# Two drive products per scan unit made on GpSimd from a DMA-spread operand, with fewer zero matmuls

### What is the reference?

```python
delta = softplus(dt @ dt_w.T + dt_b)
dA  = exp(einsum('bld,dn->lbdn', delta, A))
dBu = einsum('bld,bln,bld->lbdn', delta, Bm, xc)
h   = dA * h + dBu                       # one step of the scan
y   = einsum('lbdn,bln->bld', hs, Cm) + xc * Dp
```

### What does the change do?

The drive of pairs 3 and 7 of a unit (of the last unit only pair 3), 11 of 48, no longer goes through TensorE and VectorE. The sync engine's DMA queue copies the 8 rows of du to 128 partitions in SBUF (`u_drive`, two DMAs for a pair), and GpSimd multiplies them by B in place, in its queue behind the C products of pairs 0 and 4. The scans of those pairs read `u_drive`. The spread du matmuls of those pairs go away. The zero matmuls are placed at pair 4 of units 1 to 3 (before: 1, 4 and 6), and at 0, 3, 4, 5 and 7 of units 4 and 5 (before: all). The counts of the other waits follow.

```diff
+        def pool_pairs(u):
+            return (3, 7) if u < NU - 1 else (3,)
+        def by_pool(J):
+            return J % PAIRS in pool_pairs(J // PAIRS)
+        def own(J):
+            return sum(not by_pool(k) for k in range(J))
...
+            def spread_u(u):
+                for slot, j in enumerate(pool_pairs(u)):
+                    sp.wait_ge(du_done, u + 1)
+                    at_least(sp, scanned, 2 * pair(u - 1, j) + 2)
+                    for i in range(2):
+                        k = 2 * j + i
+                        o = 32 * (k % NSTRIP) + 8 * (k // NSTRIP)
+                        sp.dma_start(u_drive[:, slot, i, :],
+                                     du[o:o + 8, u % 2, :].rearrange("p (o t) -> p o t", o=1).to_broadcast([8, NS, CH]))\
+                            .then_inc(u_in[slot], 16)
+            for u in range(NU):
+                spread_u(u)
...
                 pool.wait_ge(silu_done, u + 1)
-                at_least(pool, du_mm, 2 * pair(u - 1, 0))
+                at_least(pool, du_mm, 2 * own(pair(u - 1, 0)))
+                for slot in range(2):
+                    at_least(pool, u_in[slot], 32 * (u - 1))
...
+            def drive_product(u, slot):
+                pool.wait_ge(u_in[slot], 32 * (u + 1))
+                pool.wait_ge(b_copied, u + 1)
+                o = u_drive[:, slot, :, :]
+                g_.tensor_tensor(o, o, b_all[:, u % 2, :].rearrange("p (o t) -> p o t", o=1).to_broadcast([P, 2, CH]),
+                                 ALU.mult).then_inc(u_driven[slot], 1)
...
                 for j in range(PAIRS):
                     c_product(u, j)
+                    if j in (0, 4) and j // 4 < len(pool_pairs(u)):
+                        drive_product(u, j // 4)
...
-                light = {0: (), 1: (1, 4, 6), 2: (1, 4, 6), 3: (1, 4, 6)}
-                return j in light.get(u, (0, 1, 2, 3, 4, 5, 6, 7))
+                light = {0: (), 1: (4,), 2: (4,), 3: (4,)}
+                return j in light.get(u, (0, 3, 4, 5, 7))
...
-                        if J + 3 < END:
+                        if J + 3 < END and not by_pool(J + 3):
                             spread_du(J + 3, i)
...
-                    dve.wait_ge(drive_done, J + 1)
+                    if by_pool(J):
+                        slot = pool_pairs(u).index(j)
+                        dve.wait_ge(u_driven[slot], u + 1)
+                        driven = u_drive[:, slot, i, way]
+                    else:
+                        dve.wait_ge(drive_done, own(J) + 1)
+                        driven = drive[:, own(J) % 3, i, way]
...
-                if J + 1 < END:
+                if J + 1 < END and not by_pool(J + 1):
                     products(J + 1)
```

More of the change, by code:

```diff
@@ L133, in build @@
         soft = sb("soft", [P, CH])
+        u_drive = sb("u_drive", [P, 2, 2, CH])
         du = sb("du", [P, 2, CH])
@@ L192, in build @@
         decay_done, drive_done = sem("decay_done"), sem("drive_done")
+        u_in, u_driven = [[sem(f"{n}{i}") for i in range(2)] for n in ("u_spread", "pool_drive_done")]
         scanned, part_done, state_added = sem("scanned"), sem("c_product"), sem("state_added")
@@ L222, in pair, with own_back @@
             return PAIRS * u + j
+        def pool_pairs(u):
[4 more added lines that the diff above has]
+            return sum(not by_pool(k) for k in range(J))
+        def own_back(J, n):
+            mine = [k for k in range(J) if not by_pool(k)]
+            return mine[-n] if len(mine) >= n else None
         def unit_before(u):
@@ L394, in b_copy @@
                 act.wait_ge(rep_mm, u + 1)
-                at_least(act, drive_done, pair(u - 1, 0))
+                at_least(act, drive_done, own(pair(u - 1, 0)))
+                for slot in range(2):
+                    at_least(act, u_driven[slot], u - 1)
                 a.activation(b_all[:, u % 2, :], SIDE[:, :], ACT.Copy).then_inc(b_copied, 1)
@@ L614, in project @@
                 else:
-                    pe.wait_ge(drive_done, NU * PAIRS)
+                    pe.wait_ge(drive_done, own(NU * PAIRS))
                     o = LAST_OUT
@@ L652, in spread_du @@
                 pe.wait_ge(du_done, u + 1)
-                at_least(pe, drive_done, J)
+                at_least(pe, drive_done, own(J))
                 if J == 0:
@@ L953, in products @@
                 dve.wait_ge(b_copied, u + 1)
-                dve.wait_ge(du_mm, 2 * J + 2)
-                at_least(dve, scanned, 2 * (J - 2))
-                v.tensor_tensor(drive[:, J % 3, :, :], psum[:, DU_BANK:DU_BANK + 2, :],
+                dve.wait_ge(du_mm, 2 * own(J) + 2)
+                if own_back(J, 3) is not None:
+                    dve.wait_ge(scanned, 2 * own_back(J, 3) + 2)
+                v.tensor_tensor(drive[:, own(J) % 3, :, :], psum[:, DU_BANK:DU_BANK + 2, :],
                                 b_all[:, u % 2, :].rearrange("p (o t) -> p o t", o=1).to_broadcast([P, 2, CH]),
@@ L970, in scans @@
                         dve.wait_ge(part_done, pair(before, j) + 1)
-                    dve.wait_ge(drive_done, J + 1)
+                    if by_pool(J):
[5 more added lines that the diff above has]
+                        driven = drive[:, own(J) % 3, i, way]
                     dve.wait_ge(decay_done, 2 * J + i + 1)
-                    v.tensor_tensor_scan(o[:, way], bank[DL_BANK + 2 * (J % 2) + i][:, way], drive[:, J % 3, i, way],
+                    v.tensor_tensor_scan(o[:, way], bank[DL_BANK + 2 * (J % 2) + i][:, way], driven,
                                          0.0 if before is None else o[:, end:end + 1], ALU.mult, ALU.add).then_inc(scanned, 1)
```

### What does the profiler show before the change?

How to read it: one execution, slowest core, us unless ns; L and a number is a source line. 1 busy time by engine, 2 the same in 40 slices (tenths; PEclk the granted TensorE clock), 3 DMA queues, 4 the chain that set the end, 5 groups by cost and what they waited for, 6 DMA issues and landing times. The chain is left out here.

```text
span 285.8 us, 3275 instructions; the slowest of 8 cores (278.1 to 285.8 us)
## 1 busy us (share of the span) xinstructions
PE 250.5 (88%) x1013; PEld 92.1 (32%) x1013; DVE 232.1 (81%) x312; ACT 133.3 (47%) x217; POOL 133.9 (47%) x73
## 2 busy tenths in 40 slices
PE   7979989867979999999999999999959898387791
PEld 3522325212222334333433343233312233034351
DVE  2653583959868999999999999999997999726783
ACT  1566022224843894478447944586303153133640
POOL 3003000136397669666966596649626367400001
PEclk9999995575796999999999999999977799659595
DMA  5993000000000000000000000000000000000002
GB/s 147 272 322 114 2 1 0 0 0 0 3 0 0 0 2 0 1 1 2 0 0 0 2 1 0 0 2 1 2 0 0 0 1 0 2 0 0 0 0 58
DMA packets 4841, 6.71 MB, mean 23 GB/s; under 512 B 2292, under 2 KB 2420, under 8 KB 4824
## 3 DMA queue, kind: packets, MB, share of 16 engines
q1 hardware_dynamic: 4000, 5.51, 6.5%
q10 hardware_dynamic: 824, 1.00, 1.2%
HBM read 6.11 MB, written 0.39 MB: 23 GB/s over the span
## 5 line engine op out<-in xcount | busy, mean ns | idle before, releaser
L409 ACT ACTIVATE psum<-psum,a_neg 128x512 f32<-128x512 f32 x96 | 60.3, 659 | 80.1 <-PE psum L536 78.9
L294 POOL TENSOR_TENSOR front<-states,c_all 128x1024 f32<-128x1024 f32 x24 | 56.4, 2353 | 60.7 <-DVE states L973 28.1
L536 PE MATMUL psum<-du,pick 32*128 32x512 f32 x192 | 70.3, 715 | 12.6 <-DVE states L956 10.5
L536 PE MATMUL psum<-delta,pick 32*128 32x512 f32 x192 | 80.4, 696 | 0.0
L294 POOL TENSOR_TENSOR front<-gamma,c_all 128x1024 f32<-128x1024 f32 x24 | 56.5, 2352 | 24.3 <-DVE gamma L973 24.3
L956 DVE TENSOR_TENSOR states<-psum,b_all 128x1024 f32<-128x1024 f32 x48 | 58.0, 1208 | 9.8 <-issue 5.3
L973 DVE TENSOR_TENSOR_SCAN states<-psum,states 128x512 f32<-128x512 f32 x48 | 57.8, 1244 | 0.0
L973 DVE TENSOR_TENSOR_SCAN gamma<-psum,gamma,states 128x512 f32<-128x512 f32 x32 | 39.1, 1263 | 0.0
L536 PEld LDWEIGHTS psum<-delta,pick 32*128 32x128 f32 x192 | 24.7, 201 | 36.2 <-issue 35.1
L536 PEld LDWEIGHTS psum<-du,pick 32*128 32x128 f32 x192 | 24.6, 206 | 26.3 <-issue 24.0
L536 PE MATMUL psum<-front,ssm_weights 128*32 128x512 f32 x192 | 29.0, 649 | 2.7 <-POOL front L294 2.7
(11 more groups left out here) (125 smaller groups left out, 250.4 us busy)
## 6 DMA issues: line engine op xcount, KB each, us to landing
gamma<-in_gamma_t SPq DMA_DIRECT2D x8, 512.0 KB, 14.2
ssm_weights<-in_pack_ssm ACTq DMA_DIRECT2D x1, 708.0 KB, 12.5
front<-in_first SPq DMA_DIRECT2D x1, 504.0 KB, 5.3
ffn_weights<-in_pack_ffn SPq DMA_DIRECT2D x1, 391.5 KB, 13.2
out<-x_rms SPq DMA_DIRECT2D x1, 256.0 KB, 2.6
mix_weights<-in_pack_mix ACTq DMA_DIRECT2D x1, 128.5 KB, 9.5
resid<-in_txt ACTq DMA_DIRECT2D x1, 128.0 KB, 6.4
out<-x_rms SPq DMA_DIRECT2D x1, 128.0 KB, 2.8
```

The lines of the kernel that those rows point to most:

```text
L294: g_.tensor_tensor(y_part[:, J % 4, :, :], h[d][:, 2 * j:2 * j + 2, :], c_all[:, u % 2, :].rearrange("p (o t) -> p o t", o=1).to_broadcast ...
L409: a.activation(o[:, :], o[:, :], ACT.Exp, scale=a_neg[:, n:n + 1]).then_inc(decay_done, 1)
L536: return t_.matmul(o, lhsT, rhs, start=start, stop=stop, **kw)
```

### What were the times without the change?

| what | value |
|---|---|
| time, median of 3 | 290.61 us (285.34 to 293.57) |
| profiled execution: time, span of its slowest core | 287.6 us, 285.8 us |
| busy: TensorE, VectorE, ScalarE, GpSimd | 250.5, 232.1, 133.3, 133.9 us |
| granted TensorE clock, mean over the slowest core's span | 0.875 of full speed |
| drive products (line 956) | 48, 58.0 us |
| scans (line 973) | 96, 115.5 us |
| C products on GpSimd (line 294) | 48, 112.9 us |

### What was expected?

The prediction took VectorE to set the pace in the middle of the kernel: 12 us saved by 11 products fewer, 6 us back from late du, nothing from the zero matmuls; net about 6 us, so 284.5 us, between 275 and 295.

### What happened to the run time?

Slower: a run takes 3.3% more time than it did.

The changed kernel takes 296.22 us (median of 4 runs, 294.75 to 297.32) against 289.01 us for the kernel before (4 runs, 285.34 to 293.57): ratio 1.0327, 95% interval 1.0205 to 1.0448, slower. Its profiled execution took 294.75 us with a span of 293.0 us.

A forecast was written before the change was run, and what follows sets the result against it.

The forecast's parts named there:

- VectorE sets the pace and 11 products are worth about 12 us: Middle of the kernel: VectorE busy 27.73 of 28 us; 11 products fewer take 11 x 1.1 = 12 us off.
- GpSimd just has room: Per unit: two more GpSimd products at 2.35 us make about 25 us busy of some 26, hardly any slack.
- the late du costs 1.2 us at each of five borders between scan units, 6 us in all: Unit borders: GpSimd's second added product delays the next du; VectorE waits some 1.2 us at each of five, 6 us.
- the zero matmuls save nothing by themselves: TensorE: taking out zero matmuls was said to save nothing by itself; no time was given to it.
- The low clock: Units 1 to 3: TensorE's clock at 0.76 loses 14 us, kernel 298 us; slower by over 2% had chance 0.18.
- the DMAs are hidden: The DMAs, running a unit ahead, should be hidden; no time was given to them.

### Why was the prediction wrong?

**The cause.** The kernel became slower, 296.2 us instead of 289.0, because the thinned zero matmuls let TensorE's clock fall, while the gain of the moved products had already been lost to a delayed du. Thinning the zero matmuls alone, in the kernel before, costs 8.1 us (297.1 against 289.0); putting them back into the changed kernel gives 5.4 us back (290.8). The moved products as such bring 10.1 us: with du ahead of the second GpSimd product and the zero matmuls as before the kernel takes 278.9 us. Placing that product ahead of du costs 11.9 us (290.8 against 278.9). So 289.0 - 10.1 + 11.9 + 5.4 = 296.2. The prediction's sum was -12 + 6 + 0: it missed by 1.9 us in the first term, 5.9 in the second and 5.4 in the third. The 5.4 is the least certain of these, as its two kernels were measured apart; with du early the same zero matmuls are worth 7.0 us (285.8 against 278.9).

**That VectorE sets the pace and 11 products are worth about 12 us: right.** The kernel with du ahead of the second GpSimd product and all zero matmuls shows units of 26.9 and 27.1 us where the kernel before has 29.0 and 29.2, and is 10.1 us faster in all (278.9 against 289.0).

**That GpSimd just has room: right.** It is busy 25.98 of 26.93 us in a unit of that kernel, and VectorE's only remaining waits ahead of products there, 6.4 us in all, are not much more than the 4.7 of the kernel before.

**That the late du costs 1.2 us at each of five borders between scan units, 6 us in all: the mechanism was right, the size was half.** It measured 11.9 us, with all zero matmuls in place. The wait by itself is not far from what was said: a unit in which the clock held took 28.8 us with du late and 26.9 with du early, 1.9 more. But at the first border TensorE stood 4.22 us for du, where with du early it stood 1.92, its du spread then took 1.21 us instead of 0.69, and VectorE's wait grew from 2.9 to 6.1 us. And in the other two full units TensorE, having stood 1.38 and 0.91 us for du, went on at a lower clock, and the units took 31.1 and 31.6 us, 4.1 and 3.7 more than with du early. The term counted the wait and not the clock behind it.

**That the zero matmuls save nothing by themselves: the step that failed.** The sum gave zero, without a reason, to taking out about half of the zero matmuls, an edit that costs 8.1 us alone and 5.4 us within the change. The low clock stood beside the sum, as a way to 298 us, and being slower by over 2% had a chance of 0.18. That rival named the mechanism that came about; that its 298 us lies near the measured 296.2 is in part luck, since it put 14 us on the clock and 6 on the late du, where the runs show 5.4 and 11.9. The rows of the kernel before did show that the clock was full in the middle, where the zero matmuls stood at three of eight pairs, and low in unit 0, where there were none and VectorE still waited; that was a reason to give the fall more weight. TensorE's busy share of 99% in the middle was no assurance, as it holds the zero matmuls and the waits that they fill.

How the clock reaches VectorE is plain in the trace. Behind a border the two levels, 2.4 and 1.2 GHz, show as 0.6 to 0.7 us against 1.1 to 1.2 us for the same spread; TensorE's queue holds eight sums of states and two 128-row matmuls ahead of the next du spread, and these take 1.94 and 2.08 us instead of 1.06 and 1.13. With the zero matmuls thinned alone, VectorE then waits 2.21 us for that spread. The Trainium skill, "TensorE: Matmul & The Clock Gate", section "What's actually happening", puts it that "the default state is throttled, and activity releases the throttle". The trace agrees: with the zero matmuls thinned alone, the granted clock of three full units in the middle is 0.80, 0.84 and 0.89, and with them it is 1.00.

**That the DMAs are hidden: nearly.** GpSimd waited four times for one, 3.9 us in all, three of them about 1.2 us; the scans that read the result did not wait for it, their waits of up to 0.8 us went to ScalarE's exponential.

### What carries over to other kernels?

A matmul of zeros that fills a wait may not be idle work (here 8.1 us hung on 22 of 46): before one is taken out, read the granted clock of a stretch with and of one without it, and price the matmuls behind it at both levels. When work moves to an engine with room, its place in that engine's queue can count for more than the room: here one product of 2.35 us, ahead of or behind du, made 12 us of difference. And a wait on TensorE may have to be priced twice, for the wait and for the clock after it: here a late du cost a unit 1.9 us where the clock held, and about 4 where it fell.

### What did the runs show of the hardware?

The clock fell after short stands: TensorE had stood 1.53 us in the kernel with only the zero matmuls thinned, and 1.38 and 0.91 us in the one with du late and all zero matmuls, and was otherwise at work with small matmuls. In that same kernel it held after a stand of 0.90 us.

Matmuls of zeros count for the clock: with 46 of them the granted clock from 114 to 200 us is 1.00 on all eight cores of the kernel before, and with 24 of them, nothing else changed, 0.82 to 0.91.

GpSimd's multiplication in SBUF ran beside VectorE at no cost that shows: 2.353 us in place, 2.352 for its C product, as before (2.352), and VectorE's scans took 1.264 us instead of 1.263.

The spread by DMA is slow. While it ran in the changed kernel, it kept the 16 DMA engines busy to 0.45 and moved 55 GB/s (the last two figures of the row), against 322 GB/s for the loads at the start of the kernel before, in its best slice:

```profile
154.00:161.00 7.00, 7.00 (x30) 1.97 (x26) 5.50 (x5) 2.56 (x5) 4.38 (x3) 0.84 0.45 55
```

The Trainium skill, "DMA: Bandwidth & Descriptors", section "Rules for kernel authors", says that an outermost dimension of c below 16 confines a DMA to at most c engines. The source here has 8 rows outermost, and 0.45 of 16 engines is 7.2, which agrees. No run here spread it otherwise.
